# First LayerNorm of a four-layer graph network done group by group inside the attention layer

### What is the reference?

```
x = LN(x + attention(x, src, dst))            # 4 heads of 32, softmax over incoming edges and self
x = LN(x + relu((x + segment_sum(x[src], dst)) @ W))
x = LN(x + edge_weighted_update(x))           # sigmoid edge weights, silu layers, own LayerNorm
x = LN(x + x @ W_self.T + b_self + mean over edges of ((x[src] + rel[type]) @ W_msg.T + b_msg))
```

### What does the change do?

The groups 0 to 4 (twenty blocks, `SOON` = 5) are normalised during attention. VectorE sends off its statistics, and GpSimd works out variance and the reciprocal root by itself (an integer first guess and three Newton steps, each operation awaited before the next). Nine batches after the group's first own step ScalarE scales one block per batch for four batches and then rounds the four into `XH1`, which has memory of its own; VectorE takes the remainder six batches after the scaling began. The last five blocks are normalised within the first steps of the adjacency layer: GpSimd adds, divides, scales and takes the remainder, VectorE has the statistics, ScalarE the Sqrt. The one-hots of step 0 are made right behind attention. The doubled slot table `SLd` is made by GpSimd instead of ScalarE. The reciprocal counts are turned after step 5, stored at step 14 and broadcast at step 18. Three engines read the flag of the general path at batch 4 instead of after the last batch.

```diff
+    SOON = BANKS - 2
+    LATE_DIV, LATE_SUM, LATE_VAR, LATE_STD, LATE_SCALE, LATE_ROWS = range(1, 7)
+    SB0 = blocks(SOON)[0]
+
+    def own_from(i):
+        return ((blocks(i)[-1] + 1) * JN - 1) // BT + 3
+
+    def rows_at(i):
+        return own_from(i) + 9
+
+    assert rows_at(SOON - 1) + 6 < NBATCH and NB - SB0 >= 1 and SB0 >= 18
...
+        XH1 = XL3
...
-            sp.wait_ge(rc_cp, 1)
-            sp.dma_start(rc_d.rearrange("o (b p) -> (o b) p", p=P), crow[:, :]).then_inc(rc_out, 16)
-            sp.wait_ge(rc_out, 16)
-            sp.dma_start(rcB, rc_d.to_broadcast([P, NN])).then_inc(rc_out, 16)
+                sp.wait_ge(own_done, 1)
+                sp.dma_start(X[:, 0:SB0, :], ins["x"][0:SB0 * P, :].rearrange("(b p) f -> p b f", p=P)).then_inc(x_in, 16)
+
             for q in range(BANKS):
                 w = even_width(q)
                 for b in range(NB):
                     s = q * NB + b
+                    if s == 14:
+                        sp.wait_ge(rc_cp, 1)
+                        sp.dma_start(rc_d.rearrange("o (b p) -> (o b) p", p=P), crow[:, :]).then_inc(rc_out, 16)
+                    if s == 18:
+                        sp.wait_ge(rc_out, 16)
+                        sp.dma_start(rcB, rc_d.to_broadcast([P, NN])).then_inc(rc_out, 16)
...
-            G.memset(vals[:, :, :, ROW0:VW], 1.0).then_inc(ones_col, 1)
+            G.memset(vals[:, :, :, ROW0:VW], 1.0).then_inc(pool_consts, 1)
+            pool.wait_ge(slots_cp, NB)
+            pool.wait_ge(mm0, 3 * KGROUPS)
+            G.tensor_copy(SLd, SLc[:, 1, :, :].unsqueeze(3).to_broadcast([P, JN, BP, 2])).then_inc(pool_consts, 1)
+
+            turns = [0]
+
+            def in_order(instr):
+                turns[0] += 1
+                instr.then_inc(pool_order, 1)
+                pool.wait_ge(pool_order, turns[0])
+
+            for i in range(SOON):
+                s = nodes(i)
+                pool.wait_ge(soon_stats, i + 1)
+                in_order(G.tensor_tensor(ma[:, s], st[:, s, 1], st[:, s, 4], ALU.subtract))
+                in_order(G.tensor_tensor(mean2[:, s], st[:, s, 1], st[:, s, 4], ALU.add))
+                in_order(G.tensor_tensor(mb[:, s], st[:, s, 2], st[:, s, 5], ALU.add))
+                in_order(G.tensor_tensor(ma[:, s], ma[:, s], ma[:, s], ALU.mult))
+                in_order(G.tensor_scalar(ma[:, s], ma[:, s], 0.25, LN_EPS, ALU.mult, ALU.add))
+                in_order(G.tensor_scalar(mb[:, s], mb[:, s], 1.0 / F, None, ALU.mult))
+                in_order(G.tensor_tensor(mb[:, s], mb[:, s], ma[:, s], ALU.add))
+                in_order(G.tensor_scalar(rstd[:, s].bitcast(i32), mb[:, s].bitcast(i32), -0.5, 1597463007.0, ALU.mult, ALU.add))
+                in_order(G.tensor_scalar(mb[:, s], mb[:, s], -0.5, None, ALU.mult))
+                for n in range(3):
+                    in_order(G.tensor_tensor(nt[:, s], rstd[:, s], rstd[:, s], ALU.mult))
+                    in_order(G.tensor_tensor(nt[:, s], nt[:, s], mb[:, s], ALU.mult))
+                    in_order(G.tensor_scalar(nt[:, s], nt[:, s], 1.5, None, ALU.add))
+                    in_order(G.tensor_tensor(rstd[:, s], rstd[:, s], nt[:, s], ALU.mult))
+                in_order(G.tensor_scalar(mean2[:, s], mean2[:, s], -0.5, None, ALU.mult))
+                G.tensor_tensor(shift[:, s], mean2[:, s], rstd[:, s], ALU.mult).then_inc(soon_scale, 1)
...
+            late = slice(SB0, NB)
+            pool.wait_ge(late_turn, LATE_DIV)
+            pool.wait_ge(wk_ready, BANKS)
+            in_order(G.tensor_tensor(NX[:, late, :], SUMS[:, late, 0:F], NX[:, late, :], ALU.add))
+            for b in range(SB0, NB):
+                h4 = NX[:, b, :].rearrange("p (h f) -> p h f", h=H)
+                in_order(G.tensor_tensor(h4, h4, rden[:, b, :].unsqueeze(2).to_broadcast([P, H, FH]), ALU.mult))
+            G.tensor_tensor(NX[:, late, :], NX[:, late, :], X[:, late, :], ALU.add).then_inc(late_turn, 1)
+            pool.wait_ge(late_turn, LATE_SCALE)
+            for b in range(SB0, NB):
+                o = G.tensor_scalar(X[:, b, :], NX[:, b, :], rstd[:, b:b + 1], shift[:, b:b + 1], ALU.mult, ALU.add)
+            o.then_inc(late_turn, 1)
+            for i in range(SOON, BANKS):
+                pool.wait_ge(xp_top, i + 1)
+                G.tensor_tensor(XL[:, nodes(i), :], X[:, nodes(i), :], XH1[:, nodes(i), :].bitcast(fp32), ALU.subtract).then_inc(xp_rest, 1)
...
+            def soon_rows(k):
+                for i in range(SOON):
+                    d = k - rows_at(i)
+                    if 0 <= d < 4:
+                        b = blocks(i)[d]
+                        if d == 0:
+                            act.wait_ge(soon_scale, i + 1)
+                        o = C.activation(X[:, b, :], NX[:, b, :], ACT.Identity, bias=shift[:, b:b + 1], scale=rstd[:, b:b + 1])
+                        if d == 3:
+                            o.then_inc(norm_act, 1)
+                    if d == 4:
+                        act.wait_ge(norm_act, i + 1)
+                        round_rows(i)
+
+            def round_rows(i):
+                C.copy(XH1[:, nodes(i), :], X[:, nodes(i), :]).then_inc(xp_top, 1)
+
             for k in range(NBATCH):
                 n = len(batch(k))
+                if k == 4:
+                    general = general_of(act)
                 act.wait_ge(z_ready, k + 1)
                 if k >= 3:
                     act.wait_ge(scattered, batch_end(k - 3))
@@ -1127,6 +1208,7 @@
                 own_values(k)
                 if k + 1 < NBATCH:
                     hots_widened(k + 1, 0)
+                soon_rows(k)
...
-            C.copy(SLd, SLc[:, 1, :, :].unsqueeze(3).to_broadcast([P, JN, BP, 2])).then_inc(pairs_ready, 1)
-
-            def round_rows(n, i):
-                norm_wait(act, n, piece_of(i))
-                C.copy(XH[:, nodes(i), :], X[:, nodes(i), :]).then_inc(xp_top, 1)
-
-            for h in range(2):
-                deviations(1, h)
-            act.wait_ge(scale_ready, 1)
-            scaled_rows(X, range(0, QNB))
-            for i in range(QBANK):
-                round_rows(1, i)
-            scaled_rows(X, range(QNB, HNB - 4))
-            for i in range(QBANK, HBANK - 1):
-                round_rows(1, i)
-            act.wait_ge(scale_ready, 2)
-            scaled_rows(X, ACT2)
-            act.wait_ge(rc_tr, 1)
-            C.copy(crow[:, :], bank(7)[0:NB, 0:P]).then_inc(rc_cp, 1)
...
-                    if q == 0 and b % 2 == 0 and HBANK - 1 + b // 2 < BANKS:
-                        round_rows(1, HBANK - 1 + b // 2)
+                    if s == 8:
+                        act.wait_ge(rc_tr, 1)
+                        C.copy(crow[:, :], bank(7)[0:NB, 0:P]).then_inc(rc_cp, 1)
+                    if s == 9:
+                        act.wait_ge(late_turn, LATE_VAR)
+                        C.activation(rstd[:, SB0:NB], mb[:, SB0:NB], ACT.Sqrt, bias=eps[:, 0:1], scale=1.0 / F).then_inc(late_turn, 1)
+                    if s == 14:
+                        act.wait_ge(late_turn, LATE_ROWS)
+                        for i in range(SOON, BANKS):
+                            round_rows(i)
...
-            def own_from(i):
-                return ((blocks(i)[-1] + 1) * JN - 1) // BT + 3
-
             def own_group(i, step):
                 if step == 0:
                     dve.wait_ge(sums_cp, blocks(i)[-1] + 1)
                     dve.wait_ge(wk_ready, i + 1)
-                if 0 <= step < len(OWN):
-                    OWN[step](i, nodes(i), loose if step == len(OWN) - 1 else link)
+                if 0 <= step < len(OWN) - 1:
+                    OWN[step](i, nodes(i), link)
+                if step == len(OWN) - 1:
+                    for b in blocks(i):
+                        o = V.bn_stats(st[:, b, :], NX[:, b, :])
+                    o.then_inc(soon_stats, 1)
+                if step == rows_at(i) + 6 - own_from(i):
+                    dve.wait_ge(xp_top, i + 1)
+                    V.tensor_tensor(XL[:, nodes(i), :], X[:, nodes(i), :], XH1[:, nodes(i), :].bitcast(fp32), ALU.subtract).then_inc(xp_rest, 1)
 
             for k in range(NBATCH):
                 n = len(batch(k))
                 a = -(-n // 3)
+                if k == 4:
+                    general = general_of(dve)
                 dve.wait_ge(gathered_up, batch_end(k))
                 zk = z[:, k % 2, 0:n, :].rearrange("p (a i) h -> p a i h", a=a)
                 V.tensor_reduce(zk, gathered(k, F, F + 4 * H).rearrange("p a i (t h) -> p a i h t", t=4), AX, ALU.add).then_inc(z_step, 1)
@@ -1686,12 +1764,25 @@
                 V.tensor_tensor(va[:, :, :, 0:F].rearrange("p a i (h f) -> p a i h f", h=H),
                                 gathered(k, 0, F).rearrange("p a i (h f) -> p a i h f", h=H),
                                 va[:, :, :, F:ROW0].unsqueeze(4).to_broadcast([P, a, n // a, H, FH]), ALU.mult).then_inc(vals_ready, 1)
-                for i in range(BANKS):
+                for i in range(SOON):
```

(147 more changed lines are left out.)

38 lines of the change are left out of this document (13 added, 25 removed).

### Where does the old version spend its time?

One profiled execution on the slowest core, in us unless ns is written; L12 is line 12 of the kernel. 1 busy time (PEld: TensorE's weight loads), 2 busy tenths in 40 slices (PEclk: granted clock), 3 DMA queues, 4 the chain that ended last, 5 costly groups with the idle time before them and its releaser, 6 DMA issues.

```text
span 1106.8 us, 28220 instructions
## 1 busy us (share of the span) xinstructions
PE 1011.4 (91%) x10463; PEld 867.9 (78%) x10463; DVE 908.4 (82%) x2226; ACT 721.2 (65%) x1559; POOL 219.2 (20%) x260
## 2 busy tenths in 40 slices
PE   3797979699999999995999989779999999999997
PEld 3343557599999999994777777669999999986775
DVE  6775999988998989987988899878787887766754
ACT  3466765555545555547899889677677677776554
POOL 4402240000000000000000000217666667620000
PEclk9899998899999999996999999899999999999998
DMA  6000020345544444412333333234444444457463
GB/s 156 1 1 1 4 67 3 110 144 153 160 137 156 145 155 157 143 46 77 104 125 125 125 112 120 86 110 141 138 135 129 130 139 128 121 185 233 149 169 115
DMA packets 79198, 128.27 MB, mean 116 GB/s; under 512 B 11147, under 2 KB 53206, under 8 KB 78828
## 3 DMA queue, kind: packets, MB, share of 16 engines
q1 hardware_dynamic: 73577, 115.20, 33.5%
q0 software_dynamic: 5056, 10.36, 3.8%
q10 hardware_dynamic: 426, 0.85, 0.3%
HBM read 101.50 MB, written 24.88 MB: 114 GB/s over the span
## 4 chain that ended last, share of the span: by engine, by line
PE 78%; DVE 11%; ACT 5%; issue 3%; DMA 3%; POOL 0%; POOLq 0%; SPq 0%; DVEq 0%; ACTq 0%
PE PS L2416 14%; PE PS L2610 14%; PE PS L2404 11%; PE PS L2593 7%; PE PS L2521 5%; PE PS L2696 5%; PE PS L2489 3%; PE PS L2496 2%; PE PS L2242 2%; PE PS L2255 2%; PE PS L2319 2%; DMA adj_d<-ring 2%; DVE vo L1584 1%; DVE ring L1580 1%; ACT X L1152 1%
## 5 line engine op out<-in xcount | busy, mean ns | idle before, releaser
L1076 ACT CAST vo<-XT 128x768 f32<-128x768 bf16 (+1 forms) x218 | 180.3, 827 | 136.7 <-PE PS L2610 64.1
L912 POOL DMA_INDIRECT XT<-tab,ring x158 | 162.9, 1031 | 109.2 <-PE PS L2610 57.7
L2416 PE MATMUL PS<-vo 128*128 128x133 f32 x1300 | 175.9, 284 | 1.1 <-DVE vo L1686 1.1
L2416 PEld LDWEIGHTS PS<-vo 128*128 128x128 f32 x1300 | 157.2, 191 | 1.2 <-issue 1.2
L2404 PE MATMUL PS<-kp,ring 128*128 128x132 bf16 x1950 | 146.1, 220 | 3.3 <-DVE ring L1554 1.8
L2610 PE MATMUL PS<-vo 128*128 128x128 f32 x984 | 132.8, 279 | 0.0
L2404 PEld LDWEIGHTS PS<-kp,ring 128*128 128x128 bf16 x1950 | 125.3, 97 | 5.5 <-DVE ring L1554 1.9
L1213 ACT CAST ring<-PS 128x512 bf16<-128x512 f32 (+1 forms) x175 | 121.3, 705 | 9.8 <-DMA adj_d<-ring 9.8
L1210 ACT CAST adjf_r<-PS 128x512 fp32r<-128x512 f32 (+1 forms) x175 | 120.3, 698 | 3.6 <-PE PS L2489 3.6
L2610 PEld LDWEIGHTS PS<-vo 128*128 128x128 f32 x984 | 118.9, 191 | 3.0 <-issue 2.4
L1562 DVE TENSOR_TENSOR XT<-iotab,XT 128x768 bf16<-128x768 bf16 (+1 forms) x218 | 119.7, 549 | 1.1 <-ACT XT L1069 1.1
(11 more groups left out here) (345 smaller groups left out, 2167.9 us busy)
## 6 DMA issues: line engine op xcount, KB each, us to landing
ring<-rows_d SPq DMA_DIRECT2D x146, 416.0 KB, 4.6
adj_d<-ring SPq DMA_DIRECT2D x100, 128.0 KB, 1.8
adj_d<-ring SPq DMA_DIRECT2D x75, 96.0 KB, 1.7
ring<-adj_d SPq DMA_DIRECT2D x11, 640.0 KB, 4.8
vo<-adj_d SPq DMA_DIRECT2D x9, 640.0 KB, 4.9
vo<-adj_d SPq DMA_DIRECT2D x8, 480.0 KB, 3.9
ring<-adj_d SPq DMA_DIRECT2D x7, 480.0 KB, 4.3
XT<-tab,ring POOLq DMA_INDIRECT x158
```

The source lines that it names most:

```text
L912: G.indirect_dma_start(far_rows[:, f % FBUF, :], None, tab[2], bass.IndirectOffsetOnAxis(ap=far_row[:, t:t + 1], axis=0)).then_inc(far_in[ ...
L1076: C.copy(ohd[:, k % 3, 0:n, :], ohb[:, k % 3, 0:n, :]).then_inc(hots_wide, 1)
L2416: T.matmul(bank(6 + b % 2)[:, 0:VW], ohd[:, k % 3, i, :], vals[:, k % 3, i, :], start=j == 0, stop=j == JN - 1).then_inc(scattered, 1)
```

### How fast was the old version?

| what | value |
|---|---|
| median of 3 runs | 1110.87 us (1110.53 to 1113.87) |
| span of the profiled execution | 1106.8 us |
| mean granted TensorE clock | 0.972 |
| busy: TensorE | 1011.4 us (91%) |
| busy: VectorE | 908.4 us (82%) |
| busy: ScalarE | 721.2 us (65%) |
| busy: GpSimd | 219.2 us (20%) |

### Did it help?

Change in run time: -1.1%.

Four runs of the changed kernel have a median of 1096.4 us (1095.24 to 1097.55), four of the kernel before 1110.7 us (1107.12 to 1113.87): a ratio of 0.9888, with an interval of 0.9864 to 0.9912. The kernel became faster by 1.1%.

What follows compares the result with a forecast made beforehand. TensorE bounds attention and the later 1.01 us steps, but waits at the seam between. Giving back 18 to 19 us, less costs of 2, 1.5, 0.7 and 1, leaves about 13.5: 1097.5 us, range 1092 to 1104.

Steps and rivals of the forecast that it cites:

- The work fits into attention: Attention layer, TensorE busy 100 of 100 us: the extra 0.69 us subtractions fit into VectorE's slack.
- The strongest way to a loss: Attention: added ScalarE and VectorE work delays 105 remaining batches by 0.2 us, 21 against 18, time 1114 us; slower 0.05.
- reading the path flag at batch 4: Attention, at batch 4 of a full TensorE: reading the flag there costs 0.7 us.
- The seam's gross gain: Between attention and adjacency layers: first step near 503 us, six steps take 6 us, giving back 18 to 19 us.
- the costs inside it: At the seam: late statistics and roots 2 us, stores delayed by the broadcast 1.5 us, GpSimd disturbing VectorE 1 us.
- GpSimd disturbing VectorE: At the seam: GpSimd's rows disturb VectorE, costing 1 us.
- the late statistics and roots: VectorE, early adjacency steps: some 4 us of late work, half hidden in its slack, 2 us left.
- The broadcast: Reciprocal counts, now at step 18: still delays stores by more than the six buffers hold, costing 1.5 us.

Runs made afterwards that it cites:

- run 1: No follow-up run: the words belong to "the first step could run 1 to 3 us behind attention", a time in the forecast.

### Why was the prediction right, and which of its terms were not?

**Why the kernel became faster.** The rows of the first twenty blocks are scaled and rounded inside attention, so TensorE no longer waits for them. The first application now starts 4.0 us behind the last scatter and not 16.1, and the stretch from that scatter to the last copied strip of the adjacency layer takes 190.7 us (190.5 in a second profile) and not 199.9. With the scaling and rounding of these rows put back behind attention, and their remainders taken in the first steps behind it, nearly nothing of the gain was left: the kernel took 1107.18 us against 1108.43 of before, a ratio of 0.9985 where the changed kernel has 0.9888. The first finished strip then came 45.8 us behind the last scatter, where it comes after 38.1 in the changed kernel and 47.2 in the one before.

**The work fits into attention: right.** It was argued that TensorE, busy 100 us of 100 there, hides what is added on the others. The strongest way to a loss was named as a delay of 0.2 us in each batch, 21 us in all, and did not come. First to last scatter took 285.5 us before and 285.6 after, while ScalarE's busy time went from 50.2 to 53.5 us in 100, VectorE's from 88.8 to 90.4, and GpSimd's from 0 to 14.1. The same pair of numbers shows no cost for reading the path flag at batch 4, for which the sum held 0.7 us.

**The seam's gross gain: right in its mechanism, not reached.** The sum put it at 18 to 19 us, on the reading that the first step could run 1 to 3 us behind attention and every further one at full pace. The build did start 0.4 us behind the last scatter, 11.0 us less than before. But the first strip took 37.7 us from its first matmul (500.6) to its copy (538.3), where it had taken 35.8 before (512.7 to 548.5). The stage gained 9.2 us, not the 14 or so that were left when the costs inside it, 4.5 us, were taken off. The gross gain itself was nearly right: without the two bubbles told of next, the first strip came 16.3 us sooner behind the last scatter than before (30.9 and 47.2 us).

**The costs against it: the terms that were mis-sized.** For GpSimd disturbing VectorE the sum held 1 us, for the late statistics and roots 2 us. Measured at the first strip, GpSimd's work cost 4.1 us and the wait for the roots 3.1. What disturbed VectorE was not the scaling of rows, which the sum named, but the additions of two tensors ahead of it. Both taken out together, the first strip came 7.2 us sooner, the stage was 7.2 us shorter and the kernel took 1089.84 us against 1098.95 of the changed kernel beside it. They are two separate bubbles, that is, short spells in which TensorE runs dry:

- While GpSimd runs a sum of 1.5 us, a comparison of VectorE that starts behind it takes 1.67 us and not 0.41, and ends 0.28 us behind it; a second one takes 1.77. With GpSimd's sum, division and addition of x left out every such comparison took at most 0.42 us, and the stage was 3.0 us shorter. The SBUF page of the Trainium skill ("SBUF — State Buffer", section "Who interferes with whom") says that VectorE and GpSimd share a pair of ports under an exclusive lock and that issue order decides who blocks; it counts in a VectorE operation with two inputs in SBUF beside a GpSimd operation that reads SBUF. The trace agrees for GpSimd's operations on two tensors: 1.67 against 0.41 us. It does not for its five scalings of one tensor each, which read SBUF too: the same comparisons started beside them and took 0.41 or 0.42 us.
- VectorE makes one-hots up to three steps ahead. At step 10 it asks for a root that ScalarE takes only behind its casts of step 9, with a table load of 1.28 us ahead of it. It waits 3.2 us, makes no one-hots meanwhile, and TensorE runs dry for 2.4 us. With the request at step 13 the wait was 0.4 us and the stage 2.3 us shorter; the whole time did not show that (0.9903 of before).

After either bubble TensorE's granted clock is 0.50, its lower level of 1.2 GHz, and a pair of application matmuls takes 1.01 us and not 0.52. It was 0.50 from 506 to 512 us, behind a stretch of 2 us in which TensorE was busy 0.34. With both bubbles gone the clock stayed at 1.00 from 500 to 530 us. The prediction counted no half clock in the new seam.

**The broadcast: a cost that did not come, and no gain either.** The sum held 1.5 us for stores that wait behind the broadcast at step 18. ScalarE did wait 1.8 us for a store near 537 us, but none of it reached TensorE. The one wait for a store that did reach it, 1.0 us behind the first strip, stands in the kernel before as well, where the broadcast was long done. These are the matmuls that waited, in the changed kernel and in the one before:

```profile
546.99 0.39 PE L2597 MATMUL PS<-ring 128*128 128x128 bf16 x4 [1.01 <-ACT ring L1277]
```

```profile
557.18 0.39 PE L2489 MATMUL PS<-ring 128*128 128x128 bf16 x4 [1.04 <-ACT ring L1213]
```

As a gain the move was worth nothing that can be measured: the broadcast moved alone, in the kernel before, gave 0.9995 (0.9985 to 1.0005), though 7.14 us of the chain of waits stood beside it.

**Why the total still came out near.** 1097.5 us were forecast, 1096.4 and 1098.95 measured. The stage accounts for 9.2 to 9.4 us of a difference of 14.3 and 11.3 us between medians. Of the first pair of profiles, 1.2 us lie ahead of attention, where its first scatter started at 215.8 and 214.6 us; over all runs that start lay between 213.0 and 215.8, so this is scatter between runs. Another 0.8 us lie behind the last strip. The repeated ratio, 0.9879 to 0.9919, allows a gain of 9.0 to 13.4 us, so the stage alone could be all of it. Whether some 2 us more come from elsewhere stays open. So it is in part luck that the first measured total lay 1 us from the forecast: the stage gave 9.2 us where the sum had some 14 for it.

### What carries over to other kernels?

Work that stands between two stages full of TensorE work is best moved into the first of them, group by group, when the last group need not be ready at the start of the second; here it cost attention nothing. Small jobs moved into the first steps of the next stage are not free: look at which engine runs ahead, ask for a result only behind the step at which its maker gets to it, and keep long GpSimd operations on two tensors away from the VectorE work that feeds TensorE. Read what a bubble costs at the first point behind it, and not only at the end of a long stage: at the first strip the two bubbles cost 4.1 and 3.1 us and together 7.2, while at the end of the stage 3.0 and 2.3 us were left of the single gains. The clock had fallen once more on the way (0.77 and 0.67 near 628 us, 1.00 without either bubble); that this took the rest is not shown. And a long transfer in the chain of waits is no gain in hand until its move has been tried alone.

### What did the runs show of the hardware that was not expected?

- A bf16 comparison of 128 x 512 on VectorE took 1.67 and 1.77 us in place of 0.41 when it started 0.12 us behind a GpSimd addition of two tensors of 1.51 and 1.61 us. Beside GpSimd's subtraction of 1.5 us a 128 x 256 comparison took 1.38 us in place of 0.28. Beside five GpSimd operations of about 1 us each that scale one tensor, comparisons of both sizes took at most 0.10 us more than alone.
- Behind each of the two bubbles the granted clock fell to half: in the changed kernel TensorE was busy 0.34 us of 502 to 504 and 0.50 was granted from 506 to 512 us; it was busy 0.90 of 516 to 518 and 0.70 of 518 to 520, and 0.50 was granted from 520 to 522. With both bubbles gone 1.00 was granted from 500 to 530 us.

```profile
502.00:504.00 2.00, 0.34 (x6) 0.30 (x6) 2.00 (x5) 1.99 (x5) 1.84 (x3) 1.00 0.02 7
...
506.00:508.00 2.00, 1.44 (x9) 0.72 (x8) 2.00 (x3) 1.07 (x2) 1.34 (x1) 0.50 0.20 66
...
516.00:518.00 2.00, 0.90 (x9) 0.47 (x6) 0.02 (x1) 1.97 (x4) 0.00 (x0) 1.00 0.39 131
518.00:520.00 2.00, 0.70 (x9) 0.71 (x9) 1.97 (x8) 0.95 (x3) 1.52 (x2) 0.78 0.12 39
520.00:522.00 2.00, 2.00 (x14) 1.48 (x12) 2.00 (x8) 1.39 (x3) 2.00 (x3) 0.50 0.13 44
```
